# Counting out-degrees beside the first SAGE layer instead of in the edge stage

## The chip, the cores and the metric

The kernel runs on one core of one Trainium2 chip. The metric is the time of one execution on the device, in microseconds (us). The engines are TensorE (PE, matrix products; PEld is its loading of weights), VectorE (DVE), ScalarE (ACT), GpSimd (POOL) and SyncE (SP), which here only starts transfers (DMA).

## The reference, cut to what matters

A graph of 6250 nodes and 106250 edges goes through four layers, each followed by a residual sum and a layer norm. Two of them count: the first, an attention layer, uses a product of every edge's 64 attributes with a vector, and the second, a three-layer SAGE network, divides each sum over neighbours by the node's out-degree.

```python
logits = z_src @ a_src + z_dst @ a_dst + e_feat @ a_e      # e_feat: 106250 x 64
...
deg = jax.ops.segment_sum(jnp.ones_like(dst, dtype=h.dtype), dst, num_segments=n)   # here dst = edge_index[0] = src
deg = jnp.maximum(deg, 1.0)[:, None]
for l in range(n_layers):
    agg = jax.ops.segment_sum(h[src], dst, num_segments=n) / deg
    h = jax.nn.relu(agg @ W_agg[l] + h @ W_self[l] + b_hid[l])
```

The third layer uses both degrees again.

## The kernel before

Nodes lie in 49 tiles of 128 (`NT`), edges in 104 groups of 1024 (`NG`). The program is a row of stages, each with a block of its own for every engine and a barrier behind it.

**The edge stage** (`edges`, lines 154 to 307). SyncE loads the edge attributes in quads of four groups (25 quads of 1 MB, then 3 groups, then one part group) into a ring of four slots, and behind quad 0 the ids `src` and `dst`. A new quad is loaded when the product three quads back has been made (line 210). GpSimd multiplies a quad by the vector (`times`, line 320) into one of two buffers `prod`, VectorE sums 64 elements to one (`dots`, line 253). In the same stage VectorE counts out-degrees: of each id it takes the lower 7 bits and the rest as bf16 numbers, builds for each group a one-hot of the place in the tile (`hot`, line 262, 8 x 128 elements) and one of the tile (`tile_hot`, line 267, 8 x 49), and TensorE multiplies them into `p_deg` (line 343). `deg_src` and the reciprocal `mean_src` come at the end (lines 301 to 305). VectorE also packs the ids to `rec`. SyncE, when it has issued `at_last`, stores `rec` and the ids to `rec_by_dst`, `src_row` and `key_row` (lines 242 to 245), waits for the stores, and the stage ends. `ranges` begins with the load of `rg_rec` (line 375).

**Later stages** make a dense matrix of edge counts, `d1`, in bf16, laid out for each pair of node tiles as 42 blocks of 128 rows x 256 columns and a number of spare blocks. A column's sum over all blocks is the out-degree of its node.

**A SAGE layer** (`layer`, line 1516) goes over 25 pairs of tiles (`over_pairs`; the last has one tile). For each pair SyncE loads `d1` in six chunks of seven blocks into three slots (`came[s % 3]` counts them in; `free`, line 2155, waits until ScalarE has widened the slot's former chunk) and one group of seven spare blocks. ScalarE widens them to `wide` (line 2199) and `wide_spare` (line 2217). TensorE multiplies each block with h split in two float32r parts, `two`, into `sums` (lines 2265, 2248); the spare blocks follow chunk 0, or chunk 4 in the first pair. The pair before is finished meanwhile: ScalarE `evict` (lines 1670, 1671, scaled by `mean_src`), VectorE `add_half` (line 1595), TensorE `turn` ahead of blocks 11 and 13 and `product` ahead of blocks 16 and 19, VectorE `finish_value` (lines 1603, 1605). `halve` (lines 2224, 2226) rounds h to `two` on VectorE ahead of the first pair, seven tiles at a time; TensorE's first pair waits for it chunk by chunk, and its spare blocks for all of it. `weights` loads a layer's weights in a stage of its own; layer 0's also loads those of the output.

`x.wait_ge(s, n)` makes an engine's queue wait until semaphore s has counted n; `.then_inc` counts at an instruction's end; `x.sem_inc(turns, 1)` is an instruction of its own that follows many waits.

Of the kernel before, what the change touches and what calls it, by code (L numbers as in the profile page):

```python
# [13 lines left out]
P = 128  # L14
# [51 lines left out]
def static(t):  # L66
    return isinstance(t, int)
# [21 lines left out]
class Kernel:  # L89
# [64 lines left out]
    def edges(self):  # L154
# [11 lines left out]
        with ExitStack() as c:  # L166
# [7 lines left out]
            src_lo = sb("src_lo", [P, NG, J], BF16)  # L174
            src_hi = sb("src_hi", [P, NG, J], BF16)
            ramp_i = sb("ramp_i", [P, P], I32)
            ramp = sb("ramp", [P, P], BF16)
# [4 lines left out]
            hot = sb("hot", [P, 2, J, P], BF16)  # L182
            part = hot[:, :, :, :].rearrange("p q j c -> p (q j c)").bitcast(I32)[:, 0:NG * J].rearrange("p (g j) -> p g j", j=J)
            tile_hot = sb("tile_hot", [P, 2, J, NT], BF16)
            most = sb("most", [P, NT], FP32)
            p_deg = c.enter_context(nc.psum_tensor("p_deg", [P, 512], FP32))
# [4 lines left out]
            numbered, cut, codes = sem("numbered"), sem("cut"), sem("codes")  # L191
            hot_ready, tile_ready, counted, kept = sem("hot_ready"), sem("tile_ready"), sem("counted"), sem("kept")
# [56 lines left out]
            def _(dve):  # L249
                def dots(i, b, groups, to):  # L250
                    dve.wait_ge(multiplied, i + 1)
                    dve.sem_inc(turns, 1)
                    dve.tensor_reduce(to.rearrange("p g j -> p (g j)"), prod[:, b, 0:groups * J, :], AX.X, ALU.add
                                      ).then_inc(summed, 1)

                def hots(i):
                    for k in range(QG):
                        g = i * QG + k
                        if not static(g) or g >= 2:
                            dve.wait_ge(counted, g - 1)  # L260
                            dve.sem_inc(turns, 1)
                        dve.tensor_tensor(hot[:, k % 2, :, :],
                                          src_lo[:, bass.ds(g, 1), :].rearrange("p g (j a) -> p (g j) a", a=1)
                                          .to_broadcast([P, J, P]),
                                          ramp[:, :].rearrange("p (a c) -> p a c", a=1).to_broadcast([P, J, P]),
                                          ALU.is_equal).then_inc(hot_ready, 1)
                        dve.tensor_tensor(tile_hot[:, k % 2, :, :],
                                          src_hi[:, bass.ds(g, 1), :].rearrange("p g (j a) -> p (g j) a", a=1)
                                          .to_broadcast([P, J, NT]),
                                          ramp[:, 0:NT].rearrange("p (a c) -> p a c", a=1).to_broadcast([P, J, NT]),  # L270
                                          ALU.is_equal).then_inc(tile_ready, 1)

                dve.memset(ids[:, :, NG - 1, :], PAD_NODE).then_inc(padded, 1)
                dots(0, 0, QG, logit_e[:, 0:QG, :])
                dve.wait_ge(numbered, 1)
                dve.tensor_copy(ramp[:, :], ramp_i[:, :]).then_inc(codes, 1)
                dve.wait_ge(loaded, 16 * n_loads)
                for w in range(2):
                    dve.tensor_copy(rec[:, :, :, w], ids[:, w, :, :]).then_inc(packed, 1)
                dve.tensor_scalar(part[:, :, :], ids[:, 0, :, :], P.bit_length() - 1, None, ALU.logical_shift_right  # L280
                                  ).then_inc(cut, 1)
                dve.wait_ge(cut, 1)
                dve.tensor_copy(src_hi[:, :, :], part[:, :, :]).then_inc(codes, 1)
                dve.wait_ge(codes, 2)
                dve.tensor_scalar(part[:, :, :], ids[:, 0, :, :], P - 1, None, ALU.bitwise_and).then_inc(cut, 1)
                dve.wait_ge(cut, 2)
                dve.tensor_copy(src_lo[:, :, :], part[:, :, :]).then_inc(codes, 1)
                dve.wait_ge(codes, 3)

                def body(i, q, r):  # L290
                    if not static(i) or i >= 1:
                        dots(i, q % 2, QG, logit_e[:, bass.ds(i * QG, QG), :])
                        hots(i - 1)

                over_quads(dve, body)
                hots(whole_quads - 1)
                dots(whole_quads, whole_quads % 2, left, logit_e[:, whole_quads * QG:NG - 1, :])
                dots(whole_quads + 1, (whole_quads + 1) % 2, 1, logit_e[:, NG - 1:NG, :])
                hots(whole_quads)
                dve.wait_ge(counted, NG)  # L300
                dve.tensor_copy(self.deg_src[:, :], p_deg[:, 0:NT]).then_inc(kept, 1)
                dve.wait_ge(kept, 1)
                dve.tensor_scalar(most[:, :], self.deg_src[:, :], 1.0, None, ALU.max).then_inc(kept, 1)
                dve.wait_ge(kept, 2)
# [2301 lines left out]
```

## Time and profile before

| | |
|---|---|
| median of 3 runs | 6456.38 us (6447.95 to 6462.25) |
| the profiled execution | 6455.83 us |
| its span in the profile | 6454.2 us |
| TensorE's mean granted clock | 0.955 of full speed |
| PE / PEld busy | 84% / 63% of the span |
| DVE / ACT / POOL busy | 43% / 44% / 20% |
| edge stage | about 25 to 356 us |
| first SAGE layer | about 2796 to 3470 us |

Busy is the share of the span in which an engine executes something. Stages have different limits, so a share over the whole span says little of one of them. A row of a group of instructions names the line, the engine, the operation, what it writes and reads, how often it ran, its busy time in all and the mean of one in ns, then the engine's idle time ahead of it and what ended that.

### The profile page before, as it was taken

The numbers are of one execution on the slowest core, as the hardware profiler recorded it, in microseconds if no ns is written. First come the engines' busy times: TensorE is split into PE (matmuls) and PEld (weight loads), VectorE is DVE, ScalarE is ACT, GpSimd is POOL, SyncE is SP. The second block draws the span as 40 slices with busy tenths as digits, with TensorE's granted clock in tenths as the row PEclk, the third lists the DMA queues.
The fourth block names the chain that finished last, engine by engine and source line by source line (L and its number), as shares of the span: only waits on it lengthen the run. The fifth ranks groups of instructions, "written<-read, shape, count | busy, mean of one in ns | idle before, by whom it ended". The sixth has DMA issues, their size and how long they took to land. (4 is left out here: it accounts for less than half of the span.)

```text
span 6454.2 us, 103419 instructions
## 1 busy us (share of the span) xinstructions
PE 5411.2 (84%) x28907; PEld 4057.9 (63%) x28908; DVE 2800.8 (43%) x6573; ACT 2852.9 (44%) x4051; POOL 1267.7 (20%) x1171
## 2 busy tenths in 40 slices
PE   1155777777568888879998999899997999998999
PEld 0134665656445555558886888788885566666887
DVE  7965666666659999830002000222223221223111
ACT  0024555555427777735554555455554000003655
POOL 5607777777300000000000000000000000000010
PEclk9998999999789999989999999999998999998999
DMA  5414444444214555543333333333332566664554
GB/s 145 81 45 132 137 137 137 142 136 138 76 45 170 199 199 199 200 108 120 119 120 105 121 120 121 113 114 117 120 119 90 183 203 195 205 202 133 168 169 141
DMA packets 723544, 891.15 MB, mean 138 GB/s; under 512 B 239127, under 2 KB 568323, under 8 KB 717170
## 3 DMA queue, kind: packets, MB, share of 16 engines
q1 hardware_dynamic: 669394, 740.52, 36.8%
q0 software_dynamic: 54048, 149.34, 7.9%
q8 instruction: 56, 0.92, 0.1%
q14 instruction: 46, 0.38, 0.0%
HBM read 697.58 MB, written 192.05 MB: 138 GB/s over the span
## 5 line engine op out<-in xcount | busy, mean ns | idle before, releaser
L2265 PE MATMUL la_sums<-two,la_wide 128*128 128x512 f32 x6174 | 1567.7, 403 | 39.6 <-ACT la_wide L2199 39.6
L2265 PEld LDWEIGHTS la_sums<-two,la_wide 128*128 128x128 f32 x6174 | 1146.4, 189 | 266.8 <-issue 40.7
L2199 ACT ACTIVATE la_wide<-la_slot 128x896 fp32r<-128x896 bf16 x882 | 782.3, 943 | 504.0 <-PE la_sums L2265 416.2
L501 POOL DMA_INDIRECT at_rows<-tab_z,at_rec x832 | 894.9, 1076 | 455.9 <-issue 378.8
L1332 PE MATMUL fi_sums<-fi_comp,fi_hot 128*128 128x400 bf16 x3136 | 599.6, 334 | 86.2 <-DVE fi_comp L1280 86.0
L694 PE MATMUL at_sums<-at_rows,at_w_e 128*128 128x257 f32 x2432 | 619.5, 412 | 41.6 <-ACT at_w_e L655 41.5
L694 PEld LDWEIGHTS at_sums<-at_rows,at_w_e 128*128 128x128 f32 x2432 | 487.4, 206 | 151.1 <-issue 79.5
L1280 DVE TENSOR_SCALAR fi_comp<-fi_ramp,fi_vt 128x800 bf16<-128x800 f16 x1568 | 563.2, 424 | 0.0
L2281 PE MATMUL gg_sums<-two_g,gg_wide 128*128 128x512 f32 x2058 | 481.0, 392 | 20.0 <-ACT gg_wide L2199 15.6
L1332 PEld LDWEIGHTS fi_sums<-fi_comp,fi_hot 128*128 128x128 bf16 x3136 | 281.5, 98 | 332.9 <-DVE fi_comp L1280 163.0
L1304 ACT ACTIVATE fi_s<-fi_sums 128x800 bf16<-128x800 f32 x392 | 333.4, 851 | 318.3 <-PE fi_sums L1332 318.3
L2281 PEld LDWEIGHTS gg_sums<-two_g,gg_wide 128*128 128x128 f32 x2058 | 389.8, 190 | 103.3 <-issue 16.0
L2199 ACT ACTIVATE gg_wide<-gg_slot 128x896 fp32r<-128x896 bf16 x294 | 279.6, 952 | 236.2 <-PE gg_sums L2281 219.7
L2397 PE MATMUL fb_sums<-parts,fb_slot 128*128 128x384 bf16 x2058 | 357.2, 330 | 29.4 <-DVE parts L1911 29.4
L687 PE MATMUL at_w_turned<-ident,at_w 128*128 128x128 f32 x1216 | 188.9, 305 | 212.4 <-ACT at_w L651 212.0
L2422 PE MATMUL fb_sums<-parts,fb_slot 128*128 128x384 bf16 x2058 | 354.4, 326 | 0.0
L1678 ACT ACTIVATE la_xT<-la_pT 128x512 f32<-128x512 f32 (+1 forms) x245 | 124.9, 510 | 482.2 <-PE la_pT L1736 310.3
L1574 POOL DMA_DIRECT2D la_xt<-x_d x49 | 26.6, 545 | 1568.9 <-POOLq L1021 1412.4
L641 ACT ACTIVATE at_shifted<-at_logit,a_dst 128x1024 f32<-128x1024 f32 x152 | 174.5, 1148 | 351.2 <-DVE at_tmax L576 334.0
L1603 DVE TENSOR_TENSOR room<-la_pY,bias 128x256 f32 (+1 forms) x98 | 41.6, 425 | 651.7 <-PE la_pY L1755 651.7
L1595 DVE SCALAR_TENSOR_TENSOR la_agg<-la_sums,mean_src,la_agg 128x256 f32<-128x256 f32 x147 | 71.2, 484 | 579.5 <-ACT la_agg L1671 579.4
L1296 ACT ACTIVATE fi_t<-fi_turn 128x896 bf16<-128x896 bf16 x343 | 309.5, 943 | 0.0
(299 smaller groups left out, 7147.5 us busy)
## 6 DMA issues: line engine op xcount, KB each, us to landing
la_slot<-d SPq DMA_DIRECT2D x432, 256.0 KB
la_slot<-d SPq DMA_DIRECT2D x432, 192.0 KB
d<-fi_s SPq DMA_DIRECT2D x49, 1568.0 KB, 5.9
d<-fi_t SPq DMA_DIRECT2D x49, 1536.0 KB, 6.0
fb_slot<-d SPq DMA_DIRECT2D x294, 224.0 KB
gg_slot<-d SPq DMA_DIRECT2D x294, 224.0 KB
at_keys<-key_row SPq DMA_DIRECT2D x104, 512.0 KB, 4.0
fb_slot<-d SPq DMA_DIRECT2D x144, 256.0 KB
```

The lines of the kernel that those rows point to most:

```text
L501: pool.indirect_dma_start(out=rows[:, s, j, :], out_offset=None, in_=table, in_offset=bass.IndirectOffsetOnAxis(ap=rec[:, s, j, 0:1], axis=0),
L687: last = nc.tensor.transpose(w_turned[:, j, :], w[:, j, :], self.ident[:, :])
L694: last = nc.tensor.matmul(sums[:, bass.ds(sl * 512, F + 1)], w_e[:, j, :], rows[:, s, j, 0:F + 1], start=(j == 0), stop=(j == J - 1))
L1280: last = dve.tensor_scalar(comp[:, j % 2, i, :], ramp[:, :], vt[:, q, 0, i, j:j + 1], None, ALU.is_equal)
L1296: act.activation(t16[:, q, g * 7 * P:(g + 1) * 7 * P], p_turn[:, (g + q) % 2, 0:7 * P], ACT.Copy).then_inc(kept, 1)
L1304: act.activation(s16[:, q, :, j * RB:(j + 1) * RB].rearrange("p (u s) c -> p u s c", u=2), sums[:, j % 2, :, 0:SW // 2].rearrange("p u (s ...
L1332: last = nc.tensor.matmul(sums[:, j % 2, u, 0:SW // 2], hot[:, j % 2, i, :], comp[:, j % 2, i, u * SW // 2:(u + 1) * SW // 2], start=(i == ...
L2199: act.activation(self.wide[:, k % HALVES, :, :], a, ACT.Copy).then_inc(self.widened, 1)
L2265: last = self.nc.tensor.matmul(sums[o], self.wide[:, (s * m + o) % HALVES, v, :], two[:, t, :, :].rearrange("p k f -> p (k f)"), start=(t ...
L2281: last = self.nc.tensor.matmul(out, self.wide[:, k % HALVES, v, :], two[:, t, :, :].rearrange("p k f -> p (k f)"), start=(t == 0), stop=(t ...
L2397: last = self.nc.tensor.matmul(sums[o][:, 0:hi - lo], self.slot[:, s, t % 7, o * P:(o + 1) * P], now[:, t, lo:hi], start=(t == 0 and i == ...
L2422: last = self.nc.tensor.matmul(sums[o][:, 0:hi - lo], self.halves(s)[:, u, :], now[:, t, lo:hi], start=(t == 0 and i == 0), stop=(t == NT ...
```

## The change

- The one-hots, the id codes and their matmuls leave the edge stage. The products of the attributes move from GpSimd to VectorE, which makes and sums a quad in turn; ScalarE packs the ids.
- In SAGE layer 0 VectorE adds up the seven blocks of each chunk (`tally`): three and three blocks, then two sums of 256, then one, then into `total`. The spare blocks are reduced by one `tensor_reduce`. TensorE sums `total` over its rows with a column of ones at the end of the pair (`pD`), and `take_degree` keeps the degree and its reciprocal, for which `evict` waits.
- A chunk's slot is now free when it has been widened and tallied.
- In the first pair the tallies go between the steps of `halve`.
- The weights of the output and of the third layer (`w_out`, `w_fb`, `bias_out`) are loaded ahead of SAGE layer 2.

```diff
 edges():
-                def dots(i, b, groups, to):
+                def dots(i, b, groups, values, to):
+                    n = groups * J
+                    if not static(i) or i >= 2:
+                        dve.wait_ge(summed, i - 1)
+                        dve.sem_inc(turns, 1)
+                    dve.tensor_tensor(prod[:, b, 0:n, :], values, a_row[:, :, :].to_broadcast([P, n, E_DIM]), ALU.mult
+                                      ).then_inc(multiplied, 1)
                     dve.wait_ge(multiplied, i + 1)
                     dve.sem_inc(turns, 1)
-                def hots(i):
...
+            @block.scalar
+            def _(act):
+                act.wait_ge(loaded, 16 * n_loads)
                 for w in range(2):
+                    act.activation(rec[:, :, :, w], ids[:, w, :, :], ACT.Copy).then_inc(packed, 1)
 layer(), VectorE:
+                def tally(p, q, s):
+                    m = len(members(p))
+                    dve.wait_ge(wide.came[s % SLOT3], p * 64 + (s // SLOT3) * 32 + 32)
+                    dve.sem_inc(tally_turns, 1)
+                    a = wide.slot[:, s % SLOT3, :, 0:m * P]
+                    k = p * (SLOTS - 1) + s
+                    w = m * P
+                    dve.tensor_tensor(three[:, :, 0:w], a[:, 0:3, :], a[:, 3:6, :], ALU.add).then_inc(leaves, 1)
+                    dve.wait_ge(leaves, k * 2 + 1)
+                    dve.sem_inc(tally_turns, 1)
+                    dve.tensor_tensor(two_sums[:, 0, 0:w], three[:, 0, 0:w], three[:, 1, 0:w], ALU.add).then_inc(leaves, 1)
+                    dve.tensor_tensor(two_sums[:, 1, 0:w], three[:, 2, 0:w], a[:, 6, :], ALU.add).then_inc(wide.tallied, 1)
+                    dve.wait_ge(leaves, k * 2 + 2)
+                    dve.sem_inc(tally_turns, 1)
+                    dve.wait_ge(wide.tallied, k + 1)
+                    dve.sem_inc(tally_turns, 1)
+                    if s == 0 and (not static(p) or p >= 2):
+                        dve.wait_ge(counted, p - 1)
+                        dve.sem_inc(tally_turns, 1)
+                    n = dve.snap(shares) if s else None
+                    to = share[:, 0:w] if s else total[:, q, 0:w]
+                    dve.tensor_tensor(to, two_sums[:, 0, 0:w], two_sums[:, 1, 0:w], ALU.add).then_inc(added, 1)
+                    dve.wait_ge(added, k + 1)
+                    dve.sem_inc(tally_turns, 1)
+                    if s:
+                        join(q, m, n)
+                def join(q, m, n):
+                    dve.sem_inc(tally_turns, 1)
+                    dve.wait_ge(joined, n + 1)
+                    dve.sem_inc(tally_turns, 1)
+                    dve.tensor_tensor(total[:, q, 0:m * P], total[:, q, 0:m * P], share[:, 0:m * P], ALU.add).then_inc(joined, 1)
+                    dve.wait_ge(joined, n + 2)
+                    dve.sem_inc(tally_turns, 1)
+                    dve.reg_add(shares, shares, 1)
...
+                def take_degree(p):
+                    dve.wait_ge(counted, p + 1)
+                    dve.sem_inc(tally_turns, 1)
+                    dve.tensor_copy(self.deg_src[:, at], pD[:, 0:m, 0]).then_inc(degree_kept, 1)
...
+                    dve.tensor_scalar(most[:, 0:m], self.deg_src[:, at], 1.0, None, ALU.max).then_inc(degree_kept, 1)
...
+                    dve.reciprocal(self.mean_src[:, at], most[:, 0:m]).then_inc(meant, 1)
+                def counting_body(p, q, u):
+                    if not static(p) or p >= 1:
+                        take_degree(p - 1)
+                        tally(p, q, 0)
+                        tally_spares(p, q)
+                        for o in range(2):
+                            add_half(p - 1, 1 - q, o)
+                        tally(p, q, 1)
+                        tally(p, q, 2)
+                        for o in range(2):
+                            finish_value(p - 1, o)
+                        for s in (3, 4, 5):
+                            tally(p, q, s)
+                    else:
+                        for s in range(SLOTS):
+                            wide.halve(dve, h, two, (s,))
+                            if 1 <= s <= 5:
+                                tally(p, q, s - 1)
+                        tally_spares(p, q)
+                        tally(p, q, 5)
 layer(), ScalarE's evict:
+                        if first:
+                            act.wait_ge(meant, p + 1)
 layer(), TensorE, at the end of a pair:
+                    if first:
+                        if not static(p) or p >= 1:
+                            pe.wait_ge(degree_kept, p * 2 - 1)
+                        pe.wait_ge(totals, p + 1)
+                        for o in members(p):
+                            last = nc.tensor.matmul(pD[:, o, :], total[:, q, o * P:(o + 1) * P], ones[:, :], start=True, stop=True)
+                        last.then_inc(counted, 1)
 Wide.free(), SyncE:
+        if self.tallied and (s >= SLOT3 or not static(p) or p >= 1):
+            sp.wait_ge(self.tallied, p * (SLOTS - 1) + s - (SLOT3 - 1))
```

`three` and `two_sums` are float16, `share` and `total` float32. `tally_spares` reduces 256 x 7 elements into `share` and calls `join`.

## Rows read from the trace of the kernel before

**Rows 1.** The page, part 1: busy time of the engines

```profile
PE 5411.2 (84%) x28907; PEld 4057.9 (63%) x28908; DVE 2800.8 (43%) x6573; ACT 2852.9 (44%) x4051; POOL 1267.7 (20%) x1171
```

**Rows 2.** Groups of instructions by line, 0 to 600 us, VectorE and GpSimd

```profile
L262 DVE TENSOR_TENSOR hot<-src_lo,ramp 128x1024 bf16<-128x1024 bf16 x104 | 151.2, 1454 | 0.0
L267 DVE TENSOR_TENSOR tile_hot<-src_hi,ramp 128x392 bf16<-128x392 bf16 x104 | 108.0, 1039 | 0.0
L253 DVE TENSOR_REDUCE logit_e<-prod 128x2048 f32 (+3 forms) x27 | 59.2, 2194 | 15.7 <-POOL prod L320 15.7
...
L320 POOL TENSOR_TENSOR prod<-at,a_row 128x2048 f32<-128x2048 f32 (+1 forms) x26 | 194.5, 7502 | 104.3 <-DVE logit_e L253 84.0 <-DMA at<-in_edge_attr_dram 20.3
```

**Rows 3.** Timeline, 72 to 91 us: start, duration, engine, line, what

```profile
72.50 16.07 POOL L320 TENSOR_TENSOR prod<-at,a_row 128x2048 f32<-128x2048 f32 x2 [7.63 <-DVE logit_e L253]
...
80.89 3.33 DVE L262 TENSOR_TENSOR hot<-src_lo,ramp 128x1024 bf16<-128x1024 bf16 x1
84.14 4.85 DVE L267 TENSOR_TENSOR tile_hot<-src_hi,ramp 128x392 bf16<-128x392 bf16 x1
88.91 1.21 DVE L262 TENSOR_TENSOR hot<-src_lo,ramp 128x1024 bf16<-128x1024 bf16 x1
...
90.05 0.55 DVE L267 TENSOR_TENSOR tile_hot<-src_hi,ramp 128x392 bf16<-128x392 bf16 x1
```

**Rows 4.** Busy time by stretch; the last three: granted clock, DMA share, GB/s

```profile
52.00:54.00 2.00, 0.00 (x0) 0.00 (x0) 0.00 (x0) 0.00 (x0) 2.00 (x1) 1.00 1.05 405
...
317.00:319.00 2.00, 0.00 (x0) 0.00 (x0) 2.00 (x2) 0.00 (x0) 2.00 (x1) 1.00 0.07 2
```

**Rows 5.** Timeline of SyncE's queue, 279 to 357 us

```profile
279.00 2.67 SPq L238 DMA_DIRECT2D at_last<-in_edge_attr_dram  x1
...
282.31 15.71 SPq L245 DMA_DIRECT2D src_row<-ids  x1
298.07 9.26 SPq L245 DMA_DIRECT2D key_row<-ids  x1
356.18 0.38 SPq L375 DMA_DIRECT2D rg_rec<-rec_by_dst  x1
```

**Rows 6.** Timelines of the first SAGE layer: pair 2, and the spare blocks six pairs later

```profile
2862.13 3.33 PE L2248 MATMUL la_sums<-two,la_wide_spare 128*128 x14
...
2872.24 0.42 DVE L1603 TENSOR_TENSOR room<-la_pY,bias 128x256 f32<-128x256 f32 x1 [11.19 <-PE la_pY L1755]
2872.70 0.29 DVE L1605 TENSOR_SCALAR room<-room 128x256 f32<-128x256 f32 x1
...
2875.35 0.42 DVE L1603 TENSOR_TENSOR room<-la_pY,bias 128x256 f32<-128x256 f32 x1 [2.36 <-PE la_pY L1755]
...
3022.78 3.33 PE L2248 MATMUL la_sums<-two,la_wide_spare 128*128 x14
```

**Rows 7.** Groups of instructions by line, VectorE, 2795 to 3465 us

```profile
L1595 DVE SCALAR_TENSOR_TENSOR la_agg<-la_sums,mean_src,la_agg 128x256 f32<-128x256 f32 x48 | 23.3, 485 | 254.2 <-ACT la_agg L1671 254.2
...
L2226 DVE TENSOR_TENSOR two<-room,two 128x1792 fp32r<-128x1792 f32 x7 | 14.2, 2025 | 0.2
...
L2224 DVE CAST two<-room 128x1792 fp32r<-128x1792 f32 x7 | 14.1, 2014 | 2.9 <-PEq L1021 2.9
```

**Rows 8.** Timeline of VectorE in the third SAGE layer, 4413 to 4417 us

```profile
4413.15 0.43 DVE L2451 BATCH_NORM_STATS2 la_stats<-la_xt 128x6 f32<-128x256 f32 x1
4413.73 0.18 DVE L2454 BATCH_NORM_AGGREGATE la_mean_var<-la_stats 128x2 f32<-128x6 f32 x1 [0.15 <-DVE la_stats L2451]
...
4415.93 0.42 DVE L1614 TENSOR_TENSOR la_xt<-la_xt,bias_out 128x256 f32<-128x256 f32 x1
4416.57 0.42 DVE L1618 TENSOR_TENSOR la_xt<-la_xt,la_pY 128x256 f32<-128x256 f32 x1 [0.22 <-DVE la_xt L1614]
```

**Rows 9.** Timeline of GpSimd at the arrival of quads 1 to 3

```profile
50.48 14.39 POOL L320 TENSOR_TENSOR prod<-at,a_row 128x2048 f32<-128x2048 f32 x3 [14.89 <-DMA at<-in_edge_attr_dram]
```

**Rows 10.** The page, part 5: the costliest group of VectorE

```profile
L1280 DVE TENSOR_SCALAR fi_comp<-fi_ramp,fi_vt 128x800 bf16<-128x800 f16 x1568 | 563.2, 424 | 0.0
```

More of the change, by code:

```diff
@@ L282, in _ @@
[L282 to L303, printed above, removed]
@@ L1536, in layer @@
             act_turns, raised, made = sem("act_turns"), sem("raised"), sem("made")
+            if first:
+                total = sb("total", [P, 2, 2 * P], FP32)
+                share = sb("share", [P, 2 * P], FP32)
+                three = sb("three", [P, 3, 2 * P], FP16)
+                two_sums = sb("two_sums", [P, 2, 2 * P], FP16)
+                leaves, added = sem("leaves"), sem("added")
+                ones = sb("ones", [P, 2], FP32)
+                most = sb("most", [P, 2], FP32)
+                pD = c.enter_context(nc.psum_tensor(f"la{l}_pD", [P, 2, 2], FP32))
+                shared, joined, totals, filled = sem("shared"), sem("joined"), sem("totals"), sem("filled")
+                counted, degree_kept, meant = sem("counted"), sem("degree_kept"), sem("meant")
+                tally_turns = sem("tally_turns")
             if final:
@@ L1642, in body @@
                                 finish_out(p - 1, 1 - q, u - 1 + q, o)
-                wide.halve(dve, h, two)
-                self.over_pairs(dve, body)
+                if first:
+                    dve.memset(ones[:, :], 1.0).then_inc(filled, 1)
+                    dve.wait_ge(filled, 1)
+                    self_trips = wide.trips(dve)
+                    shares = dve.alloc_register("la_dve_shares")
+                    spares = dve.alloc_register("la_dve_spares")
+                    dve.reg_mov(shares, 0)
+                    dve.reg_mov(spares, 0)
+                    dve.sem_inc(joined, 1)
@@ new lines, in join, with tally_spares @@
+                def join(q, m, n):
[6 more added lines that the diff above has]
+                    dve.reg_add(shares, shares, 1)
+                def tally_spares(p, q):
+                    m = len(members(p))
+                    with dve.Fori(0, self_trips):
+                        k = dve.snap(spares)
+                        n = dve.snap(shares)
+                        dve.wait_ge(wide.spare_in, k * 16 + 16)
+                        dve.sem_inc(tally_turns, 1)
+                        dve.tensor_reduce(share[:, 0:m * P], wide.spare[:, :, 0:m * P].rearrange("p t c -> p c t"), AX.X, ALU.add
+                                          ).then_inc(wide.spare_tallied, 1)
+                        dve.wait_ge(wide.spare_tallied, k + 2)
+                        join(q, m, n)
+                        dve.reg_add(spares, spares, 1)
@@ L1646, in _ @@
+                if first:
+                    self.over_pairs(dve, counting_body)
+                    take_degree(NP - 1)
+                else:
+                    wide.halve(dve, h, two, range(SLOTS))
+                    self.over_pairs(dve, body)
                 add_half(NP - 1, 0, 0)
@@ L2218, in widen_spares, with halve @@
             act.reg_add(self.act_spares, self.act_spares, 1)
-    def halve(self, dve, h, two):
-        for s in range(SLOTS):
+    def halve(self, dve, h, two, those):
+        for s in those:
             own = slice(s * 7, s * 7 + 7)
```

139 lines of the change are left out of this document (55 added, 84 removed).

## The prediction

> **What bounds the kernel now.** The page's first part comes first: TensorE is busy for 84% of the span and VectorE for 43% [rows 1]. Those are averages over stages with different limits, so the two stages that the change touches are read one at a time, by groups of lines in a window and then in order of time.
>
> The edge stage lies between about 25 and 356 us. TensorE's part in it is small; VectorE and GpSimd share it. VectorE builds 104 pairs of one-hots, `hot` and `tile_hot`, which took 151 and 108 us, and 27 dot-product sums of 59 us; GpSimd made the products in 208 us over two groups, of which the larger has a row [rows 2]. VectorE alone is thus busy for about 318 of 330 us: it sets the stage. The reader should also see that the two engines slow each other down. While a product runs on GpSimd, `hot` takes 3.33 us and `tile_hot` 4.85; left alone they take 1.21 and 0.55 [rows 3]. 104 x (1.21 + 0.55) is 183 us, so 76 of the 259 us are this stretching.
>
> Loads are not the limit here: in a burst the queue moved 405 GB/s, 2.6 us for a quad of 1.05 MB [rows 4]. At the end SyncE's queue issues `at_last` at 279.0 and the three stores of ids behind it; the transfers have died away at 317 to 319 us, yet the next stage starts only at 356.2, when VectorE is through [rows 4, 5].
>
> In the first SAGE layer TensorE is never idle for long. From one block of spare products to that of six pairs later there are 160.7 us, so a pair of node tiles takes 26.8 us [rows 6]. VectorE has about 2.4 us of work in a pair: two `add_half` of 0.485 us and two `finish_value` of 0.42 + 0.29 [rows 6, 7].
>
> **The edge stage after the change.** The one-hots, their matmuls, the id codes and GpSimd's products go; VectorE multiplies and sums each quad itself. Quad by quad: a float32 add of 1792 elements took 2.025 us [rows 7], so 2048 elements are about 2.30; the sum takes 2.27 (its group's mean of 2.19 has two short ones in it) [rows 2]. Between them lies a wait on the instruction's own completion and a `sem_inc`, 0.15 us as between `bn_stats` and `bn_aggr` [rows 8], and the next product overlaps the sum's end by 0.07: 4.65 us. The loads need 2.6, so they are hidden, and with GpSimd silent nothing stretches these.
>
> Quad 1 arrives as before at 50.5 us, since the ids still go ahead of it in SyncE's queue [rows 9]. VectorE then ends at 50.5 + 24 x 4.65 + 3.6 + 1.4 = 167 us. But something else is late next: the stores. SyncE issues the load of the last partial quad when 22 products are made, at 50.5 + 20 x 4.65 + 2.3 = 145.8, `at_last` at 146, and from that issue to quiet transfers it took 317.5 - 279.0 = 38.5 us before [rows 4, 5]. So the stage ends at 184.5 and the next begins 1 us later, at 185.5 instead of 356.2: **170.7 us saved**. Bounds: were the stores hidden altogether, 188; were a quad to take 5.2 us, at the rate of a single load outside a burst as I estimate it (twice the burst's time), 21 x 0.55 = 12 less, 159; a quad of 6.5 us makes it 130. ScalarE's copies of the ids (0.6 us in kind) lie under the loads.
>
> **The first layer after the change.** VectorE now does, in a pair, six tallies of a chunk, one of the spares, three tiny operations on the degree, and what it did before, in one fixed order; TensorE ends each pair with a wait for the last tally and two matmuls, and VectorE starts the next pair with a wait for those. So a pair is a loop over both engines, and lasts as long as the longer way round it.
>
> One tally: an add of 768 elements of 16 bits, two of 256, one of 256 into float32, and one float32 add of 256 into the running total. The last two are like `finish_value`'s add, 0.42 each [rows 6]. For 16-bit adds the trace has only bounds: `hot` (1024 elements, one operand repeated) runs at one element a cycle, which gives 0.95 and 0.41 us; a 16-bit operation with a constant did 800 in 0.424 us [rows 10], which gives about 0.42 and 0.28. The new operands are whole rows with unit stride and none is repeated, in which they are like the second; I take 0.60 and 0.31, with 0.07 of overlap for the pair: 0.60 + 0.55 + 0.42 + 0.42 = 1.99. Then four waits for completion a tally. With one turn of `sem_inc` such a gap took 0.15, with a second wait 0.22 [rows 8]; here they have one, two, three and three turns, and registers to compute: 0.15, 0.25, 0.40 and 0.40, an estimate. A tally is 3.2 us, without its last add 2.2. Bounds are 2.5 and 4.2.
>
> The Trainium skill (VectorE: DVE Perf Modes, The perf-mode tier table) has `tensor_tensor` at twice the rate when all operands are bf16 in SBUF; no row here shows it. By it the 16-bit adds would be an estimated 0.56 and 0.29, and a tally 0.08 shorter. The same page (The DRAIN you can't avoid) says that a semaphore after each operation costs nothing extra. This trace disagrees where a `sem_inc` follows the wait, with 0.15 us; what free waits would do is rival 4.
>
> The way round VectorE, from TensorE's last product of a pair: its two degree matmuls 0.5 (0.23 each, as 14 spare products take 3.33 [rows 6]), degree 1.0 (three operations of 0.18 like `bn_aggr`, gaps [rows 8]), first tally 2.2, spares 3.4 (a reduction of 1792 elements 2.0, joined for 1.2, gaps), `add_half` twice 1.05, two tallies 6.4: 14.55 us. Then `finish_value`: the second one's product is ready at 16.4 + 0.5 us, if a pair starts 3.2 us ahead of its spare block [rows 6], so it ends at 17.65. Three tallies 9.6: 27.25, and 0.2 to hand over, 27.45. The way round TensorE alone is 26.8 + 0.5 = 27.3. They are level: **+0.7 us for each of 24 pairs, 17 us.** `add_half` ends at 7.6 and 8.2 us, and TensorE wants it after 36 products of 0.23 us, at 8.7 with its 0.5, so that is just hidden. ScalarE's eviction now waits for the degree, some 1.5 us later, and still widens the next chunk before TensorE, in its spare block, needs it. SyncE's loads wait for tallies too; a chunk's slot comes free two tallies, 6.4 us, before the pair ends, and a load and widening need about 6.
>
> The first pair is different. It is paced by the rounding and splitting of h, 14.1 + 14.2 us [rows 7], and five tallies go in between: 2.2 + 4 x 3.2 = 15 us. The last pair adds its degree operations, 2 us. The layer costs 17 + 15 + 2 = **34 us**. With a tally of 2.5 us TensorE sets the pair and it is 12 + 12 + 1 = 25; with 4.2 the way round VectorE is 32.7, and the layer costs 24 x 5.9 + 22 = 164. The weights that are loaded in the third layer instead of the first cancel: the same few transfers, earlier or later, each beside a fixed stage change.
>
> **Sum.** The profiled execution took 6455.8 us, 1.6 outside its span of 6454.2, and the median of the runs is 6456.4, so the base is the same within 0.6. 6455.8 - 170.7 + 34 = 6319.
>
> **The rivals.** (1) VectorE becomes the bound of the first layer, since 16-bit adds run at one element a cycle as `hot` does: a tally of 3.8. The way round is 29.4 us, +2.6 a pair, and the layer costs 62 + 18 + 2 = 82: 6367. For it speaks that the two ways are level and every 0.1 in a tally costs 0.3 to 0.6 a pair; against it, that `hot` repeats an operand. (2) Slower than before: the completion waits, four in a tally, cost some 0.75 us each instead of 0.15 to 0.4. Then a tally is 5.0, the way round 6.65 + 6 x 5.0 = 36.7 us, and the layer costs 24 x 9.9 + 25 = 263: 6548. It decides from a tally of 4.5 up. Against it stand the gaps in [rows 8]; for it, that no row shows a gap with three turns. (3) The edge stage does not shrink as far: loads in a row are slower than in the burst, or the small packets of the stores slow the last loads; at 6.5 us a quad 6360. Against it: the burst rate held for quads issued one behind the other. (4) The waits for completion cost almost nothing, the smallest gaps of [rows 8] or less: a tally is near its lower bound of 2.5, VectorE has 2 us to spare in each pair, TensorE keeps the bound and the layer costs 25: 6310, and 6300 if the stores drain a little faster with GpSimd silent. By the page's rule on semaphores (the Trainium skill, VectorE: DVE Perf Modes, The DRAIN you can't avoid) this is the case to expect; the 0.15 us gaps speak against it.
>
> **Chances.** The forecast 0.50 (its own range 6300 to 6345), rival 1 0.26, rival 2 0.04, rival 3 0.10, rival 4 0.10. Leaving out the slow tail and the quick end, the range is 6285 to 6410: the bounds of the edge stage (188 saved with 25 lost is 6293) below, the middle between rivals 1 and the upper bound of a tally (6449) above. About 0.2%, 13 us, is what a measurement of this kernel can tell from no change; only rival 2 reaches above 6443 with any weight, so faster 0.95, same 0.01, slower 0.04.
>
> **What would show it.** The edge stage: `rg_rec` loaded at about 185 us instead of 356; quads on VectorE 4.65 us apart; SyncE waiting for its own stores at the end. The layer: spare blocks 27.3 to 27.6 us apart; the 768-element add at 0.56 to 0.60; gaps of 0.15 to 0.4; TensorE waiting for `total` by tenths. The prediction fails on the low side if the stores go faster, and on the high side if a tally takes over 3.5 us.

## The result, and the profile after

The kernel after takes 6387.57 us in the median of 4 runs (6385.6 to 6391.7), the kernel before 6457.78 on the same chip: a ratio of 0.9894, 95% interval 0.9877 to 0.9911. The change gains 70 us; 137 were forecast. Times here and below are of fast runs: one of the six of one later version, with a granted clock of 0.804, took 6820 us and is left out. The time lies in the range (6285 to 6410), but only half of the forecast gain came. The profiled execution's span went from 6454.2 to 6390.2 us.

Part 1 of the page after answers to [rows 1]. VectorE has more work than before and TensorE is busy for about the same share, so again two stages have to be read one at a time.

```profile
PE 5402.5 (85%) x28173; PEld 4042.4 (63%) x28174; DVE 2982.5 (47%) x7233; ACT 2857.5 (45%) x4053; POOL 1062.7 (17%) x1143
```

**Edge stage.** Groups of VectorE's instructions up to 185 us (line, operation, count, busy us and mean ns, idle time before them), then SyncE's queue at its end, which answers to [rows 5].

```profile
L244 DVE TENSOR_TENSOR prod<-at,a_row 128x2048 f32<-128x2048 f32 x25 | 57.0, 2282 | 20.9 <-DMA at<-in_edge_attr_dram 20.9
L248 DVE TENSOR_REDUCE logit_e<-prod 128x2048 f32 x20 | 45.7, 2286 | 5.0 <-DVE prod L244 5.0
```

```profile
148.25 2.71 SPq L227 DMA_DIRECT2D at_last<-in_edge_attr_dram  x1
151.01 0.55 SPq L231 DMA_DIRECT2D rec_by_dst<-rec_all  x1
151.61 15.72 SPq L234 DMA_DIRECT2D src_row<-ids  x1
167.37 9.26 SPq L234 DMA_DIRECT2D key_row<-ids  x1
189.99 0.37 SPq L302 DMA_DIRECT2D rg_rec<-rec_by_dst  x1
```

Product and sum take 2.28 and 2.29 us and a quad 4.74 in the loop (4.65 forecast). The next stage starts with `rg_rec` at 190.0 in place of 356.2 [rows 5]: 166.2 us saved, where 170.7 were forecast. VectorE is through at 169; the stores end the stage, as forecast.

**First SAGE layer.** From its first cast to the first operation behind its last value (`r_in`) it took 675.4 us before (2796.04 to 3471.39) and 776.6 after (2632.23 to 3408.85): **101 us more, where 34 were forecast**. The layer's own time is the better measure of what happens in it: between `rg_rec` and that first cast two profiled runs with the same code there differ by 9 us (2432.1 and 2441.5 in two experiments below). The groups of VectorE in it, against [rows 7]:

```profile
L1637 DVE TENSOR_REDUCE la_share<-la_spare 128x256 f32<-128x1792 bf16 (+1 forms) x25 | 82.7, 3309 | 10.6 <-DVE la_total L1615 10.6
L1601 DVE TENSOR_TENSOR la_three<-la_slot 128x768 f16<-128x768 bf16 (+1 forms) x150 | 82.3, 548 | 25.8 <-DVE la_total L1625 24.6
L1625 DVE TENSOR_TENSOR la_total<-la_total,la_share 128x256 f32<-128x256 f32 (+1 forms) x150 | 63.1, 421 | 61.5 <-DVE la_share L1615 53.2 <-DVE la_share L1637 8.3
...
L1604 DVE TENSOR_TENSOR la_two_sums<-la_three 128x256 f16<-128x256 f16 (+1 forms) x150 | 43.4, 289 | 22.1
...
L1657 DVE RECIPROCAL mean_src<-la_most 128x2 f32 (+2 forms) x25 | 4.2, 166 | 19.1 <-issue 15.6 <-DVE la_most L1654 2.8
L1651 DVE COPY deg_src<-la_pD 128x2 f32 (+2 forms) x25 | 4.0, 159 | 53.8 <-issue 33.2 <-PE la_pD L1826 20.6
```

Two things stand out. The spares' reduction takes 3.3 to 3.4 us. And ahead of the copy of the degree and of the reciprocal VectorE stood idle for 33.2 and 15.6 us with "issue" as the cause: it waited for nothing that the profile shows. The spare blocks, which in [rows 6] come every 26.8 us, show where:

```profile
2833.07 3.33 PE L2311 MATMUL la_sums<-two,la_wide_spare 128*128 x14
2861.33 3.33 PE L2311 MATMUL la_sums<-two,la_wide_spare 128*128 x14
2894.37 3.34 PE L2311 MATMUL la_sums<-two,la_wide_spare 128*128 x14
2922.60 3.34 PE L2311 MATMUL la_sums<-two,la_wide_spare 128*128 x14
2955.94 3.34 PE L2311 MATMUL la_sums<-two,la_wide_spare 128*128 x14
```

Pairs alternate: 28.3, 33.0, 28.2, 33.3 us. The program's loop does two pairs a trip, so the long one is the first of a trip; of the ten trips nine come back over the loop's branch, and there are nine long pairs. The timeline at the start of such a trip (start, duration, idle time before in brackets):

```profile
2795.00 0.43 DVE L1625 TENSOR_TENSOR la_total<-la_total,la_share 128x256 f32<-128x256 f32 x1 [0.42 <-DVE la_share L1615]
...
2799.27 0.16 DVE L1651 COPY deg_src<-la_pD 128x2 f32 x1 [3.85 <-issue]
2799.58 0.17 DVE L1654 TENSOR_SCALAR la_most<-deg_src 128x2 f32 x1
...
2801.57 0.17 DVE L1657 RECIPROCAL mean_src<-la_most 128x2 f32 x1 [1.81 <-issue]
2801.79 0.56 DVE L1601 TENSOR_TENSOR la_three<-la_slot 128x768 f16<-128x768 bf16 x1
2801.93 0.47 ACT L1716 ACTIVATE la_agg<-la_sums,mean_src 128x256 f32<-128x256 f32 x1 [5.54 <-DVE mean_src L1657]
```

VectorE comes back from the loop's branch and stands still for 3.85 and then 1.81 us, and ScalarE's eviction waits for `mean_src`. TensorE then waits twice, for blocks that ScalarE widens only behind the eviction, and for `add_half`:

```profile
2804.81 2.69 PE L2328 MATMUL la_sums<-two,la_wide 128*128 128x512 f32 x8 [1.86 <-ACT la_wide L2262]
...
2809.08 0.69 PE L1779 MATMUL la_pT<-ident,la_agg 128*128 128x128 f32 x2 [1.58 <-DVE la_agg L1535]
```

One more line of the page differs, the queue that brings instructions (pieces, MB, share), before and then after:

```profile
q14 instruction: 46, 0.38, 0.0%
```

```profile
q14 instruction: 97, 0.79, 0.0%
```

VectorE's loop body in this layer is 300 instructions in the program's listing (it is not in the traces, which count only part of them). The theory: the body lies such that each trip has to fetch code again. The rest of the 101 us would then be the reduction (3.4 for 2.0) and what was forecast.

### The profile page after: what moved, and what is told of

The parts are those of the page before. It is cut to its first block and busy times, and to the rows that moved or that the text cites. A ratio compares the mean times of both kernels' runs of the same rounds, so it can differ in the third digit from the quotient of the medians.

```text
span 6390.2 us, 104896 instructions
## 1 busy us (share of the span) xinstructions
PE 5402.5 (85%) x28173; PEld 4042.4 (63%) x28174; DVE 2982.5 (47%) x7233; ACT 2857.5 (45%) x4053; POOL 1062.7 (17%) x1143
## 5 line engine op out<-in xcount | busy, mean ns | idle before, releaser
L2328 PE MATMUL la_sums<-two,la_wide 128*128 128x512 f32 x6174 | 1593.5, 407 | 68.1 <-ACT la_wide L2262 64.5
L614 PEld LDWEIGHTS at_w_turned<-ident,at_w 128*128 128x128 f32 x1216 | 152.8, 157 | 256.2 <-ACT at_w L578 248.7
L2460 PEld LDWEIGHTS fb_sums<-parts,fb_slot 128*128 128x128 bf16 x2058 | 203.2, 99 | 161.6 <-issue 37.3
```

The source lines that it names most:

```text
L614: last = nc.tensor.transpose(w_turned[:, j, :], w[:, j, :], self.ident[:, :])
L2328: last = self.nc.tensor.matmul(sums[o], self.wide[:, (s * m + o) % HALVES, v, :], two[:, t, :, :].rearrange("p k f -> p (k f)"), start=(t ...
L2460: last = self.nc.tensor.matmul(sums[o][:, 0:hi - lo], self.slot[:, s, t % 7, o * P:(o + 1) * P], now[:, t, lo:hi], start=(t == 0 and i == ...
```

## Experiments: the stall at each trip

**Forty idle instructions** ahead of the layer, in a stage in which VectorE has nothing to do:

```diff
+            if name == "l0":
+                padding = self.sem(c, "we_padding")
+                @block.vector
+                def _(dve):
+                    for _ in range(40):
+                        dve.sem_inc(padding, 1)
```

> Forty idle semaphore instructions on VectorE while it waits ahead of layer 0 move that layer's loop body (300 of VectorE's instructions by the listing) by 42 places; nothing else changes. Theory (VectorE refetches code at every back branch, because a body of more than 256 instructions here begins a few instructions ahead of a border between fetched blocks and so lies in three of them): moved to lie in two, both stalls (3.7 us ahead of the copy of the degrees, 1.75 us ahead of the reciprocal) go in all 9 trips, every pair takes about 28.25 us, the clock of layer 0 comes back to 0.99, and the kernel takes 6387.6 - 9 x 5.0 = about 6342 us (6335 to 6350). Rival (the wait at a trip's start is for data, or is paid at each branch wherever the code lies): both stalls stay at 9 times each, and the time is 6388 within 5.

Measured: 6343.75 us (ratio 0.9821, 0.9804 to 0.9838), 44 us less than the kernel after for 40 instructions that do nothing. VectorE's line for the degree in it (L1659 here) and the queue of instructions:

```profile
L1659 DVE COPY deg_src<-la_pD 128x2 f32 (+2 forms) x25 | 4.0, 159 | 37.0 <-PE la_pD L1834 37.0
```

```profile
q14 instruction: 53, 0.43, 0.0%
```

No "issue" is left, the 44 extra pieces of code are gone, the pairs take 28.1 to 28.3 us from the sixth on, and the layer 731.7 in place of 776.6. The rival is out.

Part of what a stall costs is TensorE's clock. In the long pair shown above the granted clock, 1.00 (2.4 GHz) up to the first wait, was 0.50 (1.2 GHz) from about 2806 to 2813 us, behind the first wait and through the second; in the kernel with 40 idle instructions it is 1.00 in the same part of the layer. Laid beside that kernel's pair that starts at 2789.75 us, TensorE loses 3.4 us in the two waits and 2.4 us in products at half the clock (eight took 2.69 us and not 1.98, the next four 2.06 and not 1.17), and it saves 0.5 where it no longer waits for `finish_value`: 5.3 us.

**232 idle instructions** (the same edit with another number) put the body across two borders again, by the listing.

> The same with 232 idle instructions instead of 40: the body moves by 234 places and then lies in three blocks again, about 30 of its instructions ahead of the first border. Theory of the code's place: the stalls are back in all 9 trips, the second of them now some 20 to 30 instructions further on (in the first chunk's tally and not ahead of the reciprocal), and the time is that of the kernel after, 6388 within 8. If it was the idle instructions themselves that helped, or the stall has nothing to do with the place, this kernel and the one with 40 take the same time.

```profile
L1659 DVE COPY deg_src<-la_pD 128x2 f32 (+2 forms) x25 | 4.0, 159 | 61.5 <-issue 37.0 <-PE la_pD L1834 24.5
```

```profile
q14 instruction: 99, 0.81, 0.0%
```

```profile
2810.93 0.43 DVE L1633 TENSOR_TENSOR la_total<-la_total,la_share 128x256 f32<-128x256 f32 x1 [0.69 <-DVE la_share L1645]
```

Measured: 6393.37 us (0.9905, 0.9888 to 0.9921). The stall is back, 4.1 us in each of 9 trips, and so are the pieces of code. The second one is gone from its old place ahead of the reciprocal, but it isn't in the first chunk's tally either, where it was expected: the only longer gap near the trip's start stands one step further on, behind the reduction of the spares, where 0.69 us stand for 0.33. That is 6.6 us behind the trip's first instruction, and little of the wait shows. One more gap, 0.80 for 0.42, stands ahead of the last addition of a trip. The long pairs take 31.1 to 32.6 us and the layer 770.2. So it is the place of the code, and nothing about idle instructions.

The Trainium skill (Runtime: NRT & Kernel Launch, Instruction fetch mechanics) says that an engine other than TensorE holds two blocks of 256 instructions, and that a taken branch out of them waits for a fetch. The three kernels agree: by the listing's numbers this body lies across two borders, so in three blocks, in the two that stall and across one in the third; the traces show a border only by its stall. What such a wait costs here, 3.7 + 1.75 us a trip, is from the trace.

## Experiments: what the counting costs

**No counting**: degrees and their reciprocals are constants (no tally, no waits for one, no matmuls with ones).

```diff
-            first = l == 0
+            first = False
...
+                dve.memset(self.deg_src[:, :], 16.0).then_inc(constant, 1)
+                dve.memset(self.mean_src[:, :], 0.0625).then_inc(constant, 1)
```

> The kernel after without the counting: degrees and their reciprocals are constants (16 and 0.0625), so the output isn't the reference's; no tallies, no waits for them, no matmuls with ones. The edge stage is that of the kernel after, layer 0 that of the kernel before. Theory (the edge stage gives 166, the counting in layer 0 costs 101, about 5 are lost elsewhere): 6457.8 - 166 + 2 to 5 = 6294 to 6297 us, layer 0 from its first cast to its last value again 674 us in place of 775. Rival (part of the 101 is the waits for buffers or the weights moved to layer 2, not the tally): layer 0 stays above 690 and the time above 6310.

Measured: 6291.28 us (0.9745, 0.9728 to 0.9761), 3 below what was expected; the layer 673.6 us, pairs 26.8. The edge stage alone thus gives the 167 us, the counting gives 97 of them back, and the weights that moved to the third layer cost nothing.

**`add_half` first.** On the kernel with 40 idle instructions:

```diff
-                        tally_spares(p, q)
                         for o in range(2):
                             add_half(p - 1, 1 - q, o)
+                        tally_spares(p, q)
```

> The kernel with 40 idle instructions, and on VectorE the two halves of the sums are added ahead of the spares' tally instead of behind it. Theory (in a pair without a stall the 3.4 us reduction of the spares stands ahead of add_half, and TensorE waits about 1 us for its result at the turns): that wait goes, a pair takes 27.3 to 27.5 us in place of 28.25, and the kernel takes 24 x 0.8 to 1 = 19 to 24 us less than the one with 40 idle instructions: about 6320 us (6312 to 6328). Rival (VectorE's work as a whole is too much for a pair, or the matmuls with ones wait for the totals): the pair stays at 28.25 and the wait moves to the totals; 6342 within 4.

Measured: 6341.6 us (0.9816, 0.9798 to 0.9834), no gain that these runs can tell. The rival holds as to the time, though the wait did not move to the totals as it said. TensorE's groups from 2771 to 3340 us, first with the old order (40 idle instructions), then with the new:

```profile
L1808 PE MATMUL la_pY<-w_agg,la_xT 128*128 128x256 f32 x165 | 44.0, 388 | 6.1 <-DVE room L1551 6.1
...
L1787 PE MATMUL la_pT<-ident,la_agg 128*128 128x128 f32 x80 | 16.9, 293 | 5.8 <-DVE la_agg L1543 3.8 <-issue 1.8 <-ACT la_xT L1731 0.2
```

```profile
L1808 PE MATMUL la_pY<-w_agg,la_xT 128*128 128x256 f32 x168 | 45.6, 394 | 12.1 <-DVE room L1551 12.1
...
L1787 PE MATMUL la_pT<-ident,la_agg 128*128 128x128 f32 x84 | 16.6, 279 | 0.2 <-ACT la_xT L1731 0.2
```

The wait for `la_agg` went, and the one for `finish_value` (line 1551) doubled: the same work of VectorE still stands ahead of it. Here a wait was moved and not saved.

**Unit stride.** The same instruction with the same count, reading neighbours instead of every 256th element (other elements are summed):

```diff
-  wide.spare[:, :, 0:m * P].rearrange("p t c -> p c t")
+  wide.spare[:, :, :].rearrange("p t c -> p (t c)")[:, 0:7 * m * P].rearrange("p (c t) -> p c t", t=7)
```

> The kernel with 40 idle instructions, and the reduction of the spares reads the same 1792 elements with unit stride (the wrong seven are then summed, so the degrees and the output aren't the reference's; the count of elements and the instruction are the same). Theory (it is the stride that makes this instruction take 3.4 us where the prediction took 2.0 from the rows at hand, and those 1.4 us are what makes VectorE late for TensorE): the reduction takes 1.9 to 2.0 us, the idle time of TensorE for la_agg goes, a pair takes 27.3 to 27.6 us in place of 28.25, and the time is 6343.8 - 24 x 0.8 = about 6325 us (6318 to 6330). Rival (a reduction from bf16 costs that whatever the stride, or the place of the wait merely moves): 3.4 us stays, or the pair stays above 28; 6344 within 5.

```profile
L1645 DVE TENSOR_REDUCE la_share<-la_spare 128x256 f32<-128x1792 bf16 (+1 forms) x25 | 49.5, 1982 | 10.6 <-DVE la_total L1623 10.6
```

Measured: 6322.83 us (0.9792, 0.9775 to 0.9808). The reduction takes 2.02 us (the row's mean of 1.98 has a short one in it), the 2.0 of the prediction; a pair 27.3, and the layer 710.5 us, 21 less. TensorE's waits for VectorE in 20 pairs fall from 6.1 + 3.8 to 0.6 us for `pY` and none for `la_agg`. With the stall and the stride gone the layer costs 710.5 - 675.4 = 35 us, near the 34 of the forecast.

**Fewer idle semaphore instructions** in a tally (two of them, the waits stay; 80 idle ones ahead keep the body in two blocks):

```diff
                     dve.wait_ge(leaves, k * 2 + 1)
-                    dve.sem_inc(tally_turns, 1)
...
                     dve.wait_ge(joined, n + 1)
-                    dve.sem_inc(tally_turns, 1)
```

> The kernel with idle instructions (80 here, so that the shorter body again lies in two blocks), in which two of the idle semaphore instructions of each tally go: the one behind the wait for the 768-element add, and the one ahead of the running total's. The waits stay. Theory (each such instruction costs about 0.07 us of VectorE's time beside what the completion itself takes): the gap ahead of the first 256-element add falls from 0.14 to 0.07 us, that ahead of the running total from 0.42 to 0.35, VectorE gets through a tally in 2.9 us in place of 3.03, and a pair, in which TensorE waits for VectorE, takes 28.0 in place of 28.25: about 6338 us (6333 to 6343). Rival (the gaps are the completion of the write before them, the idle instructions run inside it): the gaps and the time stay, 6344 within 4.

Measured: 6327.04 us (0.9801, 0.9785 to 0.9817), 17 less than with them, more than expected; the layer takes 711.8 and not 731.7. The gaps are

```profile
2794.67 0.55 DVE L1609 TENSOR_TENSOR la_three<-la_slot 128x768 f16<-128x768 bf16 x1
2795.26 0.29 DVE L1611 TENSOR_TENSOR la_two_sums<-la_three 128x256 f16<-128x256 f16 x1
...
2796.70 0.43 DVE L1631 TENSOR_TENSOR la_total<-la_total,la_share 128x256 f32<-128x256 f32 x1 [0.31 <-DVE la_share L1622]
```

0.14 us became 0.04, and 0.42 became 0.31: such an instruction costs 0.10 us (0.07 expected), and the wait for the completion, where it stands alone, leaves a gap of 0.04. A pair takes 27.5 us.

## Experiments: a better version

**One accumulator.** Each chunk is added to a 7 x 256 fp16 accumulator in one instruction; the tree is done once a pair. Totals and ones are fp16 too.

```diff
-   three = slot[0:3] + slot[3:6]; two_sums[0] = three[0] + three[1]
-   two_sums[1] = three[2] + slot[6]; share = two_sums[0] + two_sums[1]; total += share
+   dve.tensor_tensor(acc[:, :, 0:w], other, wide.slot[:, s % SLOT3, :, 0:w], ALU.add)
+   # other is chunk 0 when s is 1, else acc; the spares are added alike
+   # once a pair: acc[0:3] += acc[3:6]; acc[0] += acc[1]; acc[2] += acc[6]; total = acc[0] + acc[2]
```

> The counting rewritten so that VectorE has less than half the work of it: the block rows of chunks 0 and 1 are added into an fp16 accumulator of 7 x 256, each further chunk and the spares are added to it in one instruction of 1792 elements (about 1.0 us), and the tree over the seven is done once in a pair; totals and ones are fp16 too. No idle instructions: the loop body falls to 150 instructions. Theory (VectorE's tally is what makes it late at the turns and for pY, the place of the code cost the other 44): VectorE's busy time in a pair falls from 16 to about 11 us, no instruction of TensorE waits for VectorE, the stalls are gone since a body of 150 instructions can't lie in three blocks, a pair takes 26.8 + 0.25 to 0.5 = 27.0 to 27.3 us, the first pair costs 5 to 8 us less: 6343.8 - 24 x 1.05 - 6 = about 6312 us (6303 to 6320). Rival (another wait in the changed layer, such as buffers that are freed later because of the tally, sets the pair): the pair stays at 27.8 or more, 6330 or more.

Measured: 6298.62 us (0.9752, 0.9736 to 0.9769), below the 6303 to 6320 expected. Between 2640 and 3290 us VectorE is busy for 265 us, in the kernel with 40 idle instructions for 409; pairs take 26.95 us, and the layer 687.8: counting costs 12 us in place of 101.

**Early stores**, on the kernel with 40 idle instructions: the three stores are issued by ScalarE, behind its copies, and not by SyncE behind the last load (`act.dma_start` for `sp.dma_start`, nothing else).

> The kernel with 40 idle instructions, and in the edge stage the three stores of indices are issued by ScalarE as soon as it has packed them, not by SyncE behind the last loads. Theory (the stage's end is those stores, 41.7 us behind the issue of the last load; VectorE is done at about 153): the next stage begins at 153 to 160 us in place of 190, and the kernel takes 6343.8 - 33 = about 6311 us (6305 to 6318). Rival (the stores' small descriptors hold up the loads of the attributes on the DMA engines, or SyncE's queue is not what sets their end): the quads become longer, the next stage begins at 175 or later, and less than 15 us are gained: over 6328.

Measured: 6322.19 us (0.9794, 0.9778 to 0.981); `rg_rec` is issued at 170.21 us in place of 190.58. That is 20 us, between the two theories. The stores no longer end the stage, but the 153 for VectorE's end was wrong: it is at 169, so 20 is all there was behind it. Expecting 33 was an error of reading; the trace of the kernel after showed the 169.

**Both:**

> Both edits, the accumulator and the early stores. They touch different stages, so both gains should add: about 6312 - 33 = 6279 us (6270 to 6290).

Measured: 6279.55 us (0.9718, 0.97 to 0.9737), as expected. The gains add.

**Products back on GpSimd**, as before the change, on the kernel with 40 idle instructions (the multiplication and its waits move to `block.gpsimd`, the sums stay).

> The kernel with 40 idle instructions, but the products of the edge stage stay on GpSimd, as before the change; the one-hots are gone all the same. Theory (GpSimd's product is slow in itself, and only partly because VectorE's one-hots ran beside it: a short product of 1536 elements took 4.40 us, so 5.9 for a quad, against 7.6 in the mean): a quad takes about 6 us in place of 4.74, the next stage begins at 50.5 + 24 x 6 + 10 = about 205 us in place of 190, and the time is 6343.8 + 15 = about 6359 us (6350 to 6375). Rival (7.6 us a quad as before): the next stage begins at about 243, 6397 us. Other rival (beside VectorE's short work GpSimd runs at 4.6 us a quad or less): 6344 within 5, and moving the products gave nothing.

```profile
L275 POOL TENSOR_TENSOR prod<-at,a_row 128x2048 f32<-128x2048 f32 (+1 forms) x26 | 115.0, 4465 | 20.9 <-DMA at<-in_edge_attr_dram 20.9
```

Measured: 6334.54 us (0.9809, 0.9793 to 0.9826). The theory had GpSimd too slow; the other rival holds, and a little more: 4.46 us a quad, below VectorE's 4.74, and `rg_rec` at 187.07 in place of 190.58. The time is 9 us lower, of which this stage explains 3.5; the kernel before was 3 us faster in this comparison too. In [rows 2] the mean product was 7.5 us, so beside the one-hots it took 70% longer. The gain of the edge stage is all from the one-hots; that the products moved to VectorE gave nothing.

**All three, and all three with a shared load**: every fourth quad is multiplied by VectorE into a buffer of its own, and GpSimd has three product buffers and not two.

> Accumulator, early stores, and the products of the edge stage on GpSimd. Theory (with the stores out of the way VectorE's or GpSimd's last work ends the stage; a quad takes 4.46 us there in place of 4.74 us): the stage is left at about 164 us in place of 170, 6279.5 - 6 = about 6273 us (6262 to 6283). Rival (GpSimd's products are held up by the stores' packets or ScalarE's issue): over 6285.

> The same, but every fourth quad is multiplied by VectorE itself into a buffer of its own, the other three by GpSimd. Theory (the stage is bound by GpSimd's 4.46 us, and the loads could come in 2.6): four quads take 3 x 4.46 = 13.4 us in place of 17.8, the stage is left at 50.9 + 19 x 4.46 + 6 = about 142 to 150 us, and the time is 6273 - 18 = about 6255 us (6245 to 6268). Rival (the two engines slow each other as the products and one-hots did before, or the loads become the bound with the stores beside them): no gain, 6273 within 6.

Measured: 6275.64 us (0.9716, 0.9704 to 0.9729) and **6250.9 us (0.9686, 0.9673 to 0.9698)**; `rg_rec` at 164.70 and 150.75. The groups of the second in the edge stage:

```profile
L292 POOL TENSOR_TENSOR prod<-at,a_row 128x2048 f32<-128x2048 f32 (+1 forms) x20 | 100.5, 5062 | 21.0 <-DMA at<-in_edge_attr_dram 21.0
```

```profile
L248 DVE TENSOR_TENSOR prod_v<-at,a_row 128x2048 f32<-128x2048 f32 x6 | 25.0, 4162 | 0.0
```

Here both engines multiply at once for a while, and each pays: VectorE's product takes 4.16 us and not 2.28, GpSimd's 5.06 in the mean and not 4.46. Four quads still take 15.4 us in place of 17.8. This is the fastest version: by the medians of that comparison 6452.62 - 6250.9 = 202 us ahead of the kernel before, nearly three times the change's gain.

## Why the prediction was right in sign and wrong in size

- **Edge stage (170.7 forecast, 166.2 measured): right.** What bounds it, what ends it and that the loads are hidden all came true, and rival 3 is out. 2.4 of the 4.5 us are the in-loop wait, 0.25 us where 0.15 was taken; the other 2 lie between the issue of `at_last` (148.25) and `rg_rec`, 41.7 us and not 39.5. About 2 us more were lost between this stage and the first layer, where runs of the same code differ by more than that.
- **The tally: right.** An add of 768 elements took 0.556 us (0.60 taken), the small ones 0.29 (0.31) and 0.42, the gaps 0.14, 0.22, 0.42 and 0.33 (0.15, 0.25, 0.40, 0.40), a tally 3.03 us (3.2). By the Trainium skill (VectorE: DVE Perf Modes, The perf-mode tier table) an estimate was 0.56 and 0.29, and the trace agrees. So rival 1's rate and rival 2's gaps of 0.75 are out, though rival 1's sum of 6367 lies nearer to the measured 6388 than the forecast's 6319 does. Rival 4 is out, since a tally took 3.03 and not 2.5; but its waits are nearly free, a gap of 0.04, and what costs is the idle instruction behind a wait, 0.10 us. The prediction did not tell the two apart.
- **"A reduction of 1792 elements 2.0": a term mis-sized.** The 2.0 came from an add with unit stride and was passed over to a reduction whose neighbours lie 512 bytes apart; it took 3.4, and the unit-stride run has the 2.0. This broke the next step, that `add_half` is "just hidden": in a pair without a stall TensorE stood idle for 0.2 us ahead of the turn and 0.3 ahead of the second product (its weight loads for more), and such a pair took 28.15 us in place of 27.3. Price 21 us.
- **What failed: the way round VectorE, "27.25, and 0.2 to hand over, 27.45".** That a pair lasts as long as the longer way round held, but the way was added up from operations and gaps, and the way back over the loop's branch stood in it at nothing, without a reason. It took 3.7 and 1.75 us in nine trips. The body was sized in microseconds and never in instructions, and in this layer's part of the trace before no idle time of VectorE is put down to "issue", so no row of it warned. Price 45 us, 9 pairs of 5 us each, the largest part of the miss.
- **The rest of the layer (34 forecast, 35 without stall and stride): partly luck.** In the unit-stride run the first pair costs 13.6 us more than before (15 forecast), the 24 steps from its spare blocks to those of the last pair 13.4 (17), but the end, from the last pair's spare blocks on, 8.2 where 2 were taken. The last pair has one tile: TensorE's work halves, VectorE's six tallies still take 2.4 us each, so TensorE waits 2.7 us for the last total, the last degree, the eviction and the turn come one behind the other, and the last products run at half the clock (2.07 and 1.91 us, before 1.13 and 1.03).
- **The range: luck in part.** It reaches up to 6410 for the sake of rival 1 and of a slow tally, and neither came; the time lies in it for other causes. Its upper bound is not summed as rival 2 is, either: 6.65 + 6 x 4.2 is 31.9 us a pair and not 32.7, which would bring the top down to about 6398.
- **Sum.** 136.7 forecast, less 45, 21, 4.5 and 1 for the rest of the layer and 2 between the stages, is 63; the profiled spans differ by 64.0.

Of the two causes the first is shown by undoing and restoring it, the second by changing the stride alone. TensorE's lower clock is part of the 45 us and not a cause of its own: it came back in the loop with the stalls gone.

## What to carry to other kernels

Count the instructions of a loop body, not only its microseconds. By the blocks of 256 instructions that the Trainium skill names (Runtime: NRT & Kernel Launch, Instruction fetch mechanics) a body longer than one block may lie across two borders. Here one of 300 stalled at every trip in two placements and not in the third, and the accumulator's body of 150 showed no such stall. Whether the longer one stalls depends on code far ahead of it. A duration taken from a row holds for the row's stride, not only for its size. When a handshake waits, shorten the work ahead of it; here changing the order only moved the wait.

## What the runs showed of the hardware

- A back branch of VectorE to code that has to be fetched: 3.7 to 4.1 us in the mean, and 1.75 more a few instructions on in one placement. In the other the next longer gap came 6.6 us later and was 0.36 us over the usual.
- A `tensor_reduce` of bf16 in SBUF: 2.02 us for 1792 elements with unit stride, 3.40 with a stride of 512 bytes. The Trainium skill (SBUF — State Buffer, Door 1: The DMA port swizzle) has a penalty for each access that goes over to a new 16-byte line. The trace agrees, with 0.8 ns an element.
- An idle `sem_inc` on VectorE costs 0.10 us in the chain of dependent instructions.
- GpSimd's float32 product of 2048 elements: 4.46 us a quad beside VectorE's sums (2.29 each, themselves not stretched), 7.5 in the mean beside its one-hots. With products on both engines: VectorE's 4.16 us in place of 2.28, GpSimd's 5.06 in the mean.
- An fp16 accumulation of 1792 elements with bf16 rows: 1.09 us, where the float32 add of as many took 2.02 [rows 7].
- TensorE's granted clock in a stalled pair: 1.00 up to and in a wait of 1.86 us, 0.50 from about 1 us behind it, with one more wait of 1.58 us, and 1.00 again 7 us later.
